# A graph layer's first stage: the low half of x's weights made by VectorE in one step, the key ring free from the beginning, and each tile of x's product read two groups later

**Trace summary.** How to read it: one execution, slowest core, us unless ns; L and a number is a source line. 1 busy time by engine, 2 the same in 40 slices (tenths; PEclk the granted TensorE clock), 3 DMA queues, 4 the chain that set the end, 5 groups by cost and what they waited for, 6 DMA issues and landing times.

```text
span 1570.8 us, 37693 instructions
## 1 busy us (share of the span) xinstructions
PE 1454.6 (93%) x15322; PEld 900.8 (57%) x15322; DVE 1091.3 (69%) x1634; ACT 801.4 (51%) x1099; POOL 404.5 (26%) x233
## 2 busy tenths in 40 slices
PE   5899898799999999899999989999999998699998
PEld 4877566454656556454555555446566565355665
DVE  8899856466888987453777849569898875556200
ACT  4388733223887878312577751247878783421000
POOL 0210132340212122530011243511212126395100
PEclk9999999799999999999999999999999998899999
DMA  5000221310000000110000000310000001402000
GB/s 125 1 2 2 54 72 53 103 58 1 2 3 2 3 3 2 55 61 1 1 3 3 2 28 27 92 35 3 2 2 3 2 2 54 119 0 81 13 26 26
DMA packets 12669, 44.22 MB, mean 28 GB/s; under 512 B 3740, under 2 KB 3990, under 8 KB 9205
## 3 DMA queue, kind: packets, MB, share of 16 engines
q1 hardware_dynamic: 11207, 39.47, 8.3%
q10 hardware_dynamic: 1308, 2.56, 0.7%
HBM read 34.35 MB, written 7.68 MB: 27 GB/s over the span
## 4 chain that ended last, share of the span: by engine, by line
PE 72%; DVE 14%; issue 7%; ACT 5%; POOL 1%; DVEq 1%; DMA 0%; ACTq 0%; POOLq 0%
PE PS L758 20%; PE PS L897 8%; PE PS L914 8%; PE PS L792 7%; PE PS L773 5%; PE PS L973 4%; PE PS L804 4%; PE PS L734 3%; DVE arena L1583 3%; PE PS L977 3%; PE PS L975 3%; ACT arena L1222 2%; PE PS L899 2%; DVE arena L1573 1%; DVE arena L1444 1%
## 5 line engine op out<-in xcount | busy, mean ns | idle before, releaser
L1583 DVE TENSOR_REDUCE arena<-PS 128x2 f32<-128x1024 f32 (+7 forms) x316 | 313.1, 997 | 32.6 <-PE PS L914 25.2
L758 PE MATMUL PS<-arena 128*128 128x512 f16 (+1 forms) x1728 | 316.0, 345 | 15.0 <-DVE arena L1544 8.9
L1213 ACT ACTIVATE arena<-PS 128x1024 f32<-128x1024 f32 (+4 forms) x324 | 266.4, 822 | 113.0 <-PE PS L899 82.4
L588 POOL TENSOR_TENSOR arena<-arena 128x708 f16<-128x708 f32 (+9 forms) x81 | 136.3, 1683 | 680.0 <-ACT arena L1222 680.0
L1573 DVE TENSOR_TENSOR arena<-arena 128x708 f16<-128x708 f32 (+7 forms) x243 | 239.6, 986 | 61.7 <-ACT arena L1222 59.0
L1222 ACT ACTIVATE arena<-arena 128x1024 f16<-128x1024 f32 (+4 forms) x324 | 275.4, 851 | 0.0
L758 PEld LDWEIGHTS PS<-arena 128*128 x1728 | 170.5, 99 | 160.2 <-issue 25.9
L973 PEld LDWEIGHTS PS<-arena 128*128 128x128 f16 (+1 forms) x2040 | 183.3, 97 | 122.0 <-issue 90.5
L973 PE MATMUL PS<-arena 128*128 128x65 f16 (+1 forms) x2040 | 220.6, 195 | 24.9 <-DVE arena L1618 13.8
L897 PE MATMUL PS<-arena 64*128 64x354 f16 (+8 forms) x1944 | 218.3, 330 | 2.3 <-ACT arena L1230 2.1
L975 PE MATMUL PS<-arena 128*128 128x64 f16 (+1 forms) x2040 | 218.2, 192 | 0.0
(11 more groups left out here) (216 smaller groups left out, 1729.6 us busy)
## 6 DMA issues: line engine op xcount, KB each, us to landing
arena<-x_spill SPq DMA_DIRECT2D x2, 2240.0 KB
arena<-in_tm_w SPq DMA_DIRECT2D x4, 1024.0 KB, 4.8
arena<-in_up_w SPq DMA_DIRECT2D x4, 1024.0 KB, 4.9
arena<-in_dn_w SPq DMA_DIRECT2D x4, 1024.0 KB, 4.8
x_spill<-arena SPq DMA_DIRECT2D x4, 896.0 KB
arena<-in_cr_w SPq DMA_DIRECT2D x3, 1024.0 KB, 4.8
out<-arena SPq DMA_DIRECT2D x10, 250.0 KB
arena<-in_x ACTq DMA_DIRECT2D x2, 1120.0 KB
```

The costliest lines, as they stand in the source:

```text
L758: last = mm_(PS[:, b * ACC + s:b * ACC + e], w[:, k, ds(m * 128, 128)], v[:, k, s:e], start=(k == 0 and i == 0), stop=(k == KD - 1 and i = ...
L1213: a_(e32[u % 3][0:rows_, :, 0:e - s], PS[0:rows_, at:at + 1024].rearrange("p (h c) -> p h c", h=2)[:, :, 0:e - s], ACT.Exp).then_inc(S["ex ...
L1583: v.tensor_reduce(part_max[g % 2][0:rows_, :, t - CHUNKS[c][0], r], PS[0:rows_, at0:at0 + 1024].rearrange("p (h c) -> p h c", h=2)[:, :, 0 ...
```

**Starting point.**

| what | value |
|---|---|
| time, median of 3 runs | 1574.2 us (1573.83 to 1574.44) |
| the profiled execution: its time / its span | 1572.61 us / 1570.8 us |
| mean granted TensorE clock, share of full | 0.978 |
| busy over the span: TensorE, VectorE, ScalarE, GpSimd | 1454.6, 1091.3, 801.4, 404.5 us |
| first key of the loop, last key product of the loop | 70.75 us, 185.5 us |
| VectorE busy from 100 to 120 us, inside the loop | 20.00 us of 20.00 |
| TensorE busy in the same stretch | 18.82 us |

**Reference program.**

```python
x = x + gnn(layernorm(x), edges)

edge_weight = sigmoid(edge_attr @ conf_w.T + conf_b)[:, 0]
deg = zeros(N).at[row].add(1.0)
dis = where(deg > 0, rsqrt(deg), 0)
norm = dis[row] * dis[col] * edge_weight
out = zeros_like(x).at[col].add(x[row] * norm[:, None])
return out @ lin_w.T + lin_b
```

**Modification.** Three parts. The low half of x's weights is made by VectorE in one fused step behind its table of bases, instead of by two GpSimd steps; ScalarE makes the high half two tiles of x earlier. TensorE declares the ten ring slots free at its beginning instead of behind the degrees, and VectorE's loop waits for its own last mask in addition. ScalarE reads each tile of x's product in group 10, 16, ... instead of 8, 14, ...

```diff
-Y_READ = 8
+Y_READ = 10
...
-            pool.wait_ge(w_loaded, 16)
-            pool.wait_ge(lin_high, 1)
-            link(g.tensor_scalar(w_in, w_in, WS, 1.0, ALU.mult, ALU.mult))
-            link(g.tensor_tensor(WL[0], w_in, WH[0], ALU.subtract))
-            pool.sem_inc(w_taken, 1)
-            pool.sem_inc(w_split, 1)
...
             mm_(DEG, zeros[:, :], iota[:, 0:NT], start=True, stop=False)
+            pe.sem_inc(hot_free, RING)
             pe.wait_ge(hi_ready, 1)
             degrees(0)
...
             mm_(DEG, zeros[:, :], iota[:, 0:NT], start=False, stop=True).then_inc(deg_done, 1)
 
-            pe.sem_inc(hot_free, RING)
             pe.wait_ge(xT_low, NT)
             pe.wait_ge(w_split, 1)
...
-                if t == 4:
+                if t == 2:
                     act.wait_ge(w_loaded, 16)
                     a_(WH[0], w_in, ACT.Copy, scale=WS).then_inc(lin_high, 1)
...
             base_table()
+            dve.wait_ge(lin_high, 1)
+            link(v.scalar_tensor_tensor(WL[0], w_in, WS, WH[0], ALU.mult, ALU.subtract))
+            dve.sem_inc(w_taken, 1)
+            dve.sem_inc(w_split, 1)
...
             dve.wait_ge(hot_free, RING)
+            dve.wait_ge(lo_ready, HOT_PARTS)
             dve.sem_inc(added, 1)
```

**After the run.** Change in run time: -0.35%.

| | before | after |
|---|---|---|
| time, median of 7 runs | 1574.44 us (1573.64 to 1575.52) | 1568.76 us (1567.89 to 1570.38) |
| ratio, 95% interval | | 0.9965 (0.9954 to 0.9976), that is 5.5 us less (3.8 to 7.2) |
| span of the profiled execution | 1570.8 us | 1566.9 us |
| first key product of TensorE's loop | 71.21 us | 69.87 us |
| ScalarE's first piece of the summed matrix (the loop is over) | 186.92 us | 182.68 us |

The kernel is faster, by twice what was forecast.

What follows compares the result with a forecast made beforehand. VectorE was taken to set the pace before the loop and, fully busy, within it. Gains of 1.2 us before the loop and 1.5 at its start sum to 2.7: 1571.5 us, range 1568.8 to 1574.3.

Steps and rivals of the forecast that it cites:

- the later reads of x's product fit ScalarE's slack and shift nothing: In the edge-summing loop: moving ScalarE's reads of x's product two groups later was counted as 0 us.
- The weights' step: Before the loop: without GpSimd's steps VectorE regains 5.2 us, pays 2.4 and 1.6; TensorE ends the degrees 1.2 us sooner.
- The free ring: At the loop's start: ten keys made ahead bring the first window's sum 1.1 us after TensorE's start, not 2.7; gain 1.5.
- The way to the other side: ScalarE's early copy and last read near the loop's end, plus TensorE's shifted clock drop, outweigh the gain: 1576 us; slower 0.07.

**Why the prediction was right in its direction and wrong in two of its three terms.**

The forecast was 1571.5 us, 2.7 us less, most likely within 0.2%; measured were 1568.76 us, 0.35% less (interval 0.24% to 0.46%), at the lower edge of its range of 1568.8 to 1574.3. That it came no further off is partly luck: 1.5 us that were counted did not come, and 3.1 us came from a part that was put at nothing.

- **Main cause of the gain.** In the loop that sums the edges VectorE sets the pace, and ten times GpSimd's subtraction for x's product (1.24 us) held one of VectorE's keys, 1.235 us instead of 0.390. With ScalarE's read two groups later the subtraction begins 0.4 us ahead of the keys, under a window sum that it does not disturb, and the held key takes 0.920. With this part of the change alone the loop ended 3.11 us sooner and the kernel took 1571.19 us against 1573.99. With the subtraction cut to two columns the five keys of such a group took 1.64 instead of 2.46 us and the loop ended 8.26 us sooner, so the block is what is paid for, and the change takes back 3 us of 8.
- **The step that failed: "the later reads of x's product fit ScalarE's slack and shift nothing".** Put at nothing, it was worth 3.11 us alone. It looked at ScalarE, which has slack, and not at what its read triggers. The trace before showed both halves: ScalarE's 0.72 us of waiting ahead of the read, and five keys in 2.46 us where five others take 1.63.
- **The weights' step: right up to the loop's start.** It said that GpSimd's two steps slow VectorE's mask and subtraction by 5.2 us, that the new step costs 2.4 and the earlier copy 1.6, net 1.2. Measured: 3.74 + 1.58 = 5.3 us back (6.07 to 2.33 and 2.08 to 0.50), 2.29 us for the step, and TensorE had the mask 1.31 us sooner. (The 2.4 for 2048 columns from 0.66 us for 500 supposes a fixed part in the 0.66; in proportion it would be 2.7.) Done alone it ended the loop 0.85 us sooner, as TensorE's slow start took a part; in the whole time this is not clear of noise (ratio 0.9980 to 1.0000).
- **The free ring: mis-sized, 1.5 us forecast.** It said that with ten keys made ahead the first sum follows TensorE's first product by 1.1 us, where it came 2.7 us after it (2.64 in the timeline, which gives the 1.5). That is 0.11 us for each of ten products, which TensorE reaches only in later groups. Measured: 2.30 us, because the key products came 0.194 us apart there; VectorE makes a key in 0.32 us and its two products took 0.39, so TensorE set the pace and keys made ahead bought almost nothing. With the ring alone the kernel's time did not move (ratio 0.9998, 0.9989 to 1.0008), in a profiled execution whose products stayed slow until 76.5 us. With 24 wide products ahead of the changed kernel's loop the key products came 0.104 us apart, the first sum 1.35 us after the first: 1.3 of the forecast's 1.5 us against the kernel before, though the added products cost more.
- **The way to the other side** (ScalarE's early copy and last read, a shifted clock, 1576 us) did not come: VectorE's subtraction behind the copy started 1.47 us later, near the 1.6 counted, the ten later reads waited for nothing and held up no sum at the loop's end, and TensorE's mean granted clock is 0.978 of full in both profiled executions.

What stays open: the loop ends 4.24 us sooner and the profiled spans differ by 3.9, while the medians differ by 5.7. The interval of 3.8 to 7.2 us holds all of these; whether anything behind the loop adds to the gain was not settled. The three parts alone sum to 3.52 us of the loop's 4.24; the rest may come from the differing moment at which TensorE's products reach the full rate, which no run held fixed.

**What to carry to other kernels.**

When an instruction of an engine with slack is moved, follow what it triggers to the engine that sets the pace: here a read on ScalarE started a step on GpSimd, and the place of that step against VectorE's instructions was worth 0.3 us each time. Look for one long instance in a group of equal instructions (388/390/1235 ns): the mean of the group (420 ns over the kernel) hides it. Before a lead is counted as a gain, check that the engine that is to use it runs at its later rate at that moment; price its products there from the same shape at the same place, not from its pace at another moment.

**What the runs showed of the hardware.**

- A running GpSimd instruction holds up some of VectorE's instructions by a large part of its own length. One key in the read group lasts 1235 ns under a GpSimd subtraction of 1.24 us, the others 390; a mask takes 6.07 instead of 2.31 us beside one of 4.18 us. The window sum, with one operand in PSUM, takes 0.38 us with or without it. The Trainium skill, page "SBUF — State Buffer", section "Who interferes with whom", says that the two engines share a pair of ports as an exclusive lock, that the one that issues second "fully blocks", and that a VectorE instruction with at most one SBUF input outside the two-port modes does not contend. The mask, with two inputs in SBUF, and the window sum agree with it. The key has one tensor in SBUF, so its hold fits only if it runs in a two-port mode, and no trace shows its mode; for 230 columns it takes 0.390 us, no less than the window sum's 0.38 for as many.
- TensorE came out of the degree products (10 columns each, 0.108 us apart, no gap) at half rate: 230 columns in 0.192 to 0.194 us, which is one column a cycle at 1.2 GHz, where the same products took 0.104 us behind 4.6 us of wide products, near the 0.096 us of 2.4 GHz. The profile's granted clock is 1.00 in these stretches and does not show it, so that the clock is the cause is inferred from the spacing of equal products. The rise came at another moment in each kernel: at about 73.9 us in the kernel before, 73.5 in the changed one, 76.5 with the ring alone. The Trainium skill, page "TensorE: Matmul & The Clock Gate", section "Part 1: The HAM clock gate", says that the array stands at 1.2 GHz until its activity releases it, and that the moment varies from run to run. The two spacings agree with the first; each of these kernels has one profiled execution, so no two runs of the same kernel show the second.
